# Attention: the four groups of transpositions of the next batch in four consecutive units, the last one in the next slot

## The diff under test

`WORK[p][u]` lists the items of slot p, unit u. The four TURN items stood in units 2, 3, 3, 4 of slot 4. They now stand in units 2, 3, 4 of slot 4 and unit 0 of slot 5, ahead of the two items of the first product that are in that unit as before. All other items keep their units; the items and their order are the same.

```diff
-PER_SLOT = (4, 6, 6, 6, 6, 6, 7, 7)
-TURN_AT = (2, 3, 3, 4)
+PER_SLOT = (3, 7, 6, 6, 6, 6, 7, 7)
+TURN_AT = (2, 3, 4)
 CARRIED_AT = (0, 0, 1, 1)
 SLOT_ORDER = [(NEXT_FROM + i) % PAIRS for i in range(PAIRS)]
 WORK = {p: [[] for _ in range(UNITS)] for p in SLOT_ORDER}
 for i, p in enumerate(SLOT_ORDER):
     for j in range(PER_SLOT[i]):
 
-        WORK[p][j * UNITS // PER_SLOT[i] if i else TURN_AT[j]].append(SEQUENCE[sum(PER_SLOT[:i]) + j])
+        WORK[p][(max(j - 1, 0) * UNITS // 6 if i == 1 else j * UNITS // PER_SLOT[i]) if i else TURN_AT[j]].append(SEQUENCE[sum(PER_SLOT[:i]) + j])
```

## What the kernel has to compute

```python
h = _layernorm(x, axis=-1) * (1 + ca) + sa        # sa, ca: one row per batch
qkv = einsum('btc,fc->btf', h, W_attn)            # 16 heads of 32
att = softmax(causal(einsum('bhqd,bhkd->bhqk', q, k)) / sqrt(32))
out = einsum('bhqk,bhkd->bhqd', att, v)
x = x + ga * einsum('bto,co->btc', out, W_proj)
# ... a second norm and a three-layer MLP follow
```

## Baseline

| what | value |
|---|---|
| profiled execution, its own time | 1635.03 us |
| span of its trace | 1633.2 us |
| PE busy (TensorE matmul) | 1524.7 us, 93% |
| DVE (VectorE), ACT (ScalarE), POOL (GpSimd) busy | 947.4, 639.6, 441.2 us |
| attention phase | up to about 730 us of the span |
| one output gather on DVE (L661 and L664) | 0.55 and 0.17 us |
| one row maximum of unit 4 on DVE (L687) | 0.66 us |
| one high part h[0] on DVE (L616) | 0.81 us |
| one low part h[1] on POOL (L466) | 1.27 us |
| one prob_lo on POOL (L485) | 1.16 us |
| one scaling of o_rows on POOL (L496) | 0.63 us |
| one weighted head on PE (20 matmuls, L809) | 0.75 us |

### Profiler output for the unedited kernel

One profiled execution on the slowest core, in us unless ns is written; L12 is line 12 of the kernel. 1 busy time (PEld: TensorE's weight loads), 2 busy tenths in 40 slices (PEclk: granted clock), 3 DMA queues, 4 the chain that ended last, 5 costly groups with the idle time before them and its releaser, 6 DMA issues.

```text
span 1633.2 us, 33455 instructions
## 1 busy us (share of the span) xinstructions
PE 1524.7 (93%) x12032; PEld 1345.3 (82%) x12032; DVE 947.4 (58%) x2191; ACT 639.6 (39%) x1282; POOL 441.2 (27%) x456
## 2 busy tenths in 40 slices
PE   5489999999999999984899999999999999999998
PEld 1367878787878787863899999999999999999998
DVE  2467778787778777664744444444544444444442
ACT  2137676766676666682421112211221212121211
POOL 0326565656565656571000000000000000000000
PEclk9599999999999999996899999999999999999999
DMA  5153434353434343415410011101110011000100
GB/s 232 34 140 88 117 94 120 87 122 85 118 90 119 88 115 92 98 49 170 146 46 34 26 33 45 45 0 45 45 45 16 29 45 45 27 31 32 46 14 13
DMA packets 75272, 116.98 MB, mean 72 GB/s; under 512 B 10568, under 2 KB 27976, under 8 KB 74704
## 3 DMA queue, kind: packets, MB, share of 16 engines
q1 hardware_dynamic: 68816, 107.31, 23.9%
q10 hardware_dynamic: 6400, 8.92, 1.5%
HBM read 48.52 MB, written 16.81 MB: 40 GB/s over the span
## 4 chain that ended last, share of the span: by engine, by line
PE 52%; DVE 1%; DMA 1%; SPq 0%; ACT 0%; issue 0%; POOL 0%; DVEq 0%; POOLq 0%
PE feature L1222 33%; PE token L1203 17%; PE feature L1193 1%; PE token L1184 1%; DVE w L1134 1%; DMA b_rows<-b 0%; DMA w_ring<-wproj_t 0%; DVE y L1088 0%; DVE wproj L1134 0%; DVE y L1086 0%; ACT w L1040 0%; DVE attn_tiles L1112 0%; SPq L964 0%; POOL mlp_rstd L1001 0%; DVE gated L1126 0%
## 5 line engine op out<-in xcount | busy, mean ns | idle before, releaser
L1222 PE MATMUL feature<-y,w 128*128 128x256 f32 x3072 | 377.4, 284 | 5.3 <-DVE w L1134 5.3
L1222 PEld LDWEIGHTS feature<-y,w 128*128 128x128 f32 x3072 | 374.1, 190 | 6.9 <-DVE w L1134 5.6
L1034 ACT ACTIVATE mlp_full<-feature,b_cols 128x256 f32<-128x256 f32 x256 | 119.8, 474 | 648.0 <-PE feature L1222 618.0
L485 POOL TENSOR_TENSOR prob_lo<-prob,prob_hi 128x512 f16<-128x512 f32 x256 | 296.5, 1164 | 133.5 <-ACT prob L573 133.1
L1086 DVE CAST y<-mlp_full 128x256 fp32r<-128x256 f32 x256 | 75.1, 293 | 302.3 <-ACT mlp_full L1034 302.0
L566 ACT ACTIVATE prob_hi<-key_score 128x512 f16<-128x512 f32 x320 | 191.0, 597 | 122.6 <-PE key_score L789 119.9
L1001 POOL TENSOR_TENSOR mlp_rstd<-mlp_var_eps,mlp_minus_half 128x2 f32<-128x2 f32 x16 | 11.1, 696 | 798.8 <-DVE mlp_var_eps L1107 798.8
L726 PE MATMUL lin<-h_parts,wqkv 128*128 128x512 f32 x768 | 214.7, 403 | 1.2 <-DVE h_parts L616 1.2
L1222 PEld LDWEIGHTS feature<-turned,w 128*128 128x128 f32 x1536 | 189.2, 191 | 5.1 <-DVE w L1134 3.8
L1222 PE MATMUL feature<-turned,w 128*128 128x256 f32 x1536 | 189.8, 285 | 3.4 <-DVE turned L1088 3.4
L573 ACT ACTIVATE prob<-key_score 128x512 f32<-128x512 f32 x320 | 190.6, 596 | 0.0
(11 more groups left out here) (94 smaller groups left out, 1903.7 us busy)
## 6 DMA issues: line engine op xcount, KB each, us to landing
stack<-qk_parts SPq DMA_DIRECT2D x384, 128.0 KB, 2.4
x_tiles<-x SPq DMA_DIRECT2D x32, 256.0 KB, 3.3
attn_dram<-o_rows SPq DMA_DIRECT2D x32, 256.0 KB, 2.4
attn_tiles<-attn_dram SPq DMA_DIRECT2D x16, 512.0 KB, 4.3
res_tiles<-x SPq DMA_DIRECT2D x16, 512.0 KB, 3.6
out<-res_tiles ACTq DMA_DIRECT2D x16, 512.0 KB, 2.8
wmod_sb<-wmod SPq DMA_DIRECT2D x4, 1536.0 KB, 16.2
w_ring<-w_t SPq DMA_DIRECT2D x12, 512.0 KB, 6.5
```

The lines of the kernel that those rows point to most:

```text
L485: nc.gpsimd.tensor_tensor(prob_lo[:, key[1] % 2, u, :], prob[:, u, :], prob_hi[:, key[1] % 2, u, :], ALU.subtract).then_inc(lo_pool, 1)
L1034: nc.scalar.activation(full[:, f % 2, :], fbank[f % 4][:, 0:CH], ACT.Relu, bias=bias[:, f:f + 1])\
L1222: mm = nc.tensor.matmul(fbank[f % 4][:, 0:CH], weights[:, wl, c, f * P:(f + 1) * P], data[:, dl, c, :], start=(c == 0 and i == 0), stop=(c ...
```

## Forecast, written ahead of the run

TensorE's own order was taken to set the pace. Five handovers losing 1.3 us and two losing 0 gave about 6.5 us, of which 5 was taken as added time: 1640 us, range 1630 to 1645 us.

## Measured

The edit cost 0.57% of the run time.

The change makes the kernel slower: 1644.72 us median of 5 runs (1642.19 to 1646.65) against 1635.27 us, the median of 5 runs of the kernel before (1633.43 to 1636.17), a ratio of 1.0057 with a 95% interval of 1.0042 to 1.0072. The profiled execution took 1646.65 us, with a span of 1644.9 us.

A forecast was written before the change was run, and what follows sets the result against it.

The forecast's parts named there:

- The wait in front of the third transposition shrinks from 2.2 to about 0.8 us: TensorE, each handover: with the third transposition behind the weighted values and unit 4, its bank wait falls 2.2 to 0.8 us.
- The first product starts 0.6 us later: VectorE, slot 4: output gather and row maximum precede the third high part, whose bank the product needs; about 0.6 us later.
- GpSimd's fourth low part costs 0.8 us more: GpSimd: the fourth low part falls behind one more prob_lo and the output scaling; the product's fourth item waits 0.8 us more.
- The two add up, 1.3 us in a handover at full clock: Later first product and later fourth low part together: a handover at full clock loses some 1.3 us.
- A handover whose clock fell before about breaks even: In about two of seven handovers, loss 0 if the shorter waits spare the clock, whose fall cost some 1.3 us.
- The count gave 6.5 us, and 5 was taken: Whole kernel: 5 x 1.3 + 2 x 0, about 6.5 us lost; 5 taken since queues may overlap better than counted.
- The other side: VectorE and GpSimd start late parts earlier, most of 15.4 us returns: about 1624 us; chance of faster by over 0.2% 0.23.

## Review

### Why the prediction was right, and which of its terms were off

The main cause of the slower kernel: the two late transpositions pushed the parts of h that the first product reads behind other work on in-order engines, above all behind prob_lo and the output scaling on GpSimd. The time from one handover (the point where the transpositions of the next batch begin) to the next rose from 81.28 to 82.80 us, seven times. With the late parts put first in their unit on GpSimd, VectorE and ScalarE, and TensorE's order left as changed, it was 81.29 us again, and the kernel took 1633.66 us against 1636.51 us for the kernel before on that chip.

- **Direction and size.** Forecast was a slower kernel, 1640 us in a range of 1630 to 1645; measured were 1644.72 us. The direction and the mechanism held, but the loss of 9.45 us is twice the 4.7 us forecast, and the time lies only 0.28 us inside the range.
- **The wait in front of the third transposition shrinks from 2.2 to about 0.8 us.** It did: 0.86 us, and 0.17 us in front of the fourth transposition.
- **The first product starts 0.6 us later, as VectorE's gather and row maximum stand ahead of the third high part.** It started 0.48 us later. By the durations that the prediction named it would have been 0.7 (462.67 + 0.72 + 0.66 + 0.81 = 464.86, against 464.18); on the engine each of these instructions starts some 0.1 us before the one ahead of it ends. The reason was half of it: with the high part put ahead of them on VectorE alone, the wait fell only from 1.27 to 1.07 us, since ScalarE's modulation came just as late behind its exponentials. Putting both ahead brought it to 0.78 us.
- **GpSimd's fourth low part costs 0.8 us more.** The fourth item of the first product came 1.41 us late, 0.93 us beyond the first shift. (The prediction's own durations, four low parts, three prob_lo and the scaling, make 9.2 us and not the 9.0 that it counted.) Putting that low part ahead of prob_lo and the scaling took 0.85 us off the period, from 82.80 to 81.95 us.
- **The two add up, 1.3 us in a handover at full clock.** By its own terms, 0.6 and 0.8, the sum is 1.4; measured were 1.52 us. The sum is close, but the step treated the two as independent losses in a row, and they were not. Putting the first right on VectorE and ScalarE left the period at 82.78 us, because TensorE then waited for GpSimd's third and fourth low parts. The third low part has no term of its own in the prediction, yet the product's third item hangs on it. In the order GpSimd first each part shows: 0.85 us for the fourth low part, 0.18 us for the third, and then 0.48 us for the third high part, which make 1.51 us.
- **A handover whose clock fell before about breaks even.** The periods of before with the lower level of the clock were 82.63 and 82.58 us, so 82.80 us is a loss of 0.2 us and not of nothing. Behind one of the seven handovers of the changed kernel the clock fell as well, at 554 us, which cost 0.55 us more.
- **The count gave 6.5 us, and 5 was taken, since the queues may overlap better than counted.** This is the step that failed. They overlapped no better: the first six periods together grew from 489.87 to 496.82 us, 6.95 us, and the seventh handover adds about 1.5 us, so 8.5 us came from the handovers where 6.5 had been counted and 5 taken. The profiled pair differs by 11.7 us. Of the 3.2 us left, 1.2 us arose ahead of the first handover (131.0 to 132.2 us; the clock in the 105 to 110 us window is 0.69 against 1.00) and the other 2.0 us behind the last one, where among others the MLP's wait for a split weight is longer (7.3 against 5.3 us). The change edits nothing there and no run isolates them; executions of one kernel differ by as much (nineteen of the kernel before: 1631.95 to 1641.13 us).
- **The other side: 1624 us, if VectorE and GpSimd start the late parts earlier than reckoned.** Nothing of it came. GpSimd worked without a gap from 467.04 to 475.94 us, 8.9 us, about the 9.0 us counted ahead of the run.

The Trainium skill, Perfetto Trace Analysis, Optimization Strategy, advises to find the gaps of the engine in question, see what it is waiting for, and make those dependencies start sooner or complete faster. This trace agrees on the aim and shows what it costs to miss it: moving the waiting instruction later, from a 2.28 us wait to one of 0.86 us, started no dependency sooner and made three of them later (the third high part and the third and fourth low parts), and the period grew by 1.52 us.

### What to carry to other kernels

- A wait on the saturated engine is not gone when the waiting instruction moves later. Follow what that instruction feeds: here the chain transposition, modulation, high part, low part was longer than the slack behind it, and each unit's delay put one more prob_lo ahead of it on GpSimd.
- Where several in-order engines are late together, removing one wait alone can measure as nothing. Undo them from the one that releases last, and compare a period inside the trace: 0.2 us of 80 showed clearly there, where whole executions scatter by several us.
- Within a unit, work that the next stage needs belongs ahead of work that has a slot to spare.

### What the runs showed of the hardware

The same wait can end with the clock at either level. Before the change TensorE stood idle for 2.28 us in six handovers and 1.73 us in the first; the granted clock behind it was 0.50, that is 1.2 GHz, in two of them for about 3.4 us, and 1.00 in the others. After the change, with no wait above 1.27 us at a handover, it still fell once in seven. In the six other kernels made from it, 42 handovers in all, it fell once, behind a handover whose longest wait was 1.07 us. The kernel with the late parts first on all three engines has the same period as the kernel before and is 0.2% faster; its ten runs lie between 1631.0 and 1634.6 us, where the nineteen of the kernel before lie between 1633.8 and 1641.1 us. That fits one or two falls of about 1.3 us spared in each execution, but only the profiled executions show the clock by handover. The mean granted clock of a whole execution points the same way: of the nineteen it is 0.975 in one of the fastest (1633.86 us) and 0.968 to 0.969 in the three slowest (1639.29 to 1641.07 us), and in the ten it stays between 0.973 and 0.975.

The Trainium skill, TensorE: Matmul & The Clock Gate, section What's actually happening, says that the gate has two states, half and full rate, and is set by how busy TensorE has been. On the two levels the windows here agree: they show 0.50 and 1.00, and values between only where a change of level falls inside a window. What sets the level these runs do not settle, since the same wait of 2.28 us ended with either.
